# Summing weight blocks of 2048 columns whole behind six items of a head, in place of halves behind eleven

## What was changed

The list of items behind which VectorE makes a sum goes from eleven to six; each sum takes a whole block of 2048 columns and writes one partial sum in place of two. The waits on the sums' counter count blocks.

```diff
-V_AFTER = (1, 2, 4, 5, 7, 8, 10, 11, 13, 14, 15)
+V_AFTER = (1, 4, 7, 10, 12, 15)
...
             if b >= V_RING:
-                e.wait_ge(p_v, 2 * (b - V_RING + 1))
+                e.wait_ge(p_v, b - V_RING + 1)
...
-        e.wait_ge(p_v, 2 * NV)
+        e.wait_ge(p_v, NV)
...
-        def abs_half(i):
-            b, half = divmod(i, 2)
+        def abs_block(b):
             e.wait_ge(v_in[b % V_RING], 16 * (b // V_RING + 1))
-            e.reduce_sum(out=acc_col(V_FIRST + b, half), in_=svr[:, b % V_RING, 1024 * half:1024 * half + 1024],
+            e.reduce_sum(out=acc_col(V_FIRST + b), in_=svr[:, b % V_RING, :],
                          axis=AX, apply_absolute_value=True).then_inc(p_v, 1)
...
-                if i in V_AFTER and pk < 2 * NV:
-                    abs_half(pk)
+                if i in V_AFTER and pk < NV:
+                    abs_block(pk)
                     pk += 1
```

More of the change, by code:

```diff
@@ L871, in dve_prog @@
                     q_copy(h + 1)
-                if i in V_AFTER and pk < 2 * NV:
-                    abs_half(pk)
+                if i in V_AFTER and pk < NV:
+                    abs_block(pk)
                     pk += 1
-        assert pk == 2 * NV
+        assert pk == NV
         weight_scales()
```

## What the kernel has to compute

```python
def _weight_quant(w):
    scale = jnp.clip(jnp.mean(jnp.abs(w)), EPS, None)
    wq = jnp.clip(jnp.round(w / scale), -1.0, 1.0) * scale
    return w + jax.lax.stop_gradient(wq - w)
...
q = x @ w_dq.T @ w_uq.T
kv = x @ w_dkv.T @ w_ukv.T
...
attn = softmax(q k^T * SCALE + causal mask); out = (attn @ v) @ w_out.T
...
gate = _bitlinear(x, w_gate); up = _bitlinear(x, w_up)
return _bitlinear(silu(gate) * up, w_down)
...
x = x + _L0_attn_ref(xn, ...) + _L0_ffn_ref(xn, ...)
```

## Where the time went without the edit

| | before |
|---|---|
| time, median of 3 | 2228.97 us (2228.25 to 2380.0) |
| the profiled execution's own time | 2228.57 us |
| its span on the slowest core | 2227.0 us |
| TensorE, VectorE, ScalarE busy | 2151.2, 1407.2, 1321.8 us |
| VectorE's 160 half sums | 193.4 us, 1209 ns each |
| share of TensorE in the chain that ended last | 84% |

### Its profile

How to read it: one execution, slowest core, us unless ns; L and a number is a source line. 1 busy time by engine, 2 the same in 40 slices (tenths; PEclk the granted TensorE clock), 3 DMA queues, 4 the chain that set the end, 5 groups by cost and what they waited for, 6 DMA issues and landing times.

```text
span 2227.0 us, 41982 instructions; the slowest of 8 cores (2220.4 to 2227.0 us)
## 1 busy us (share of the span) xinstructions
PE 2151.2 (97%) x13596; PEld 1127.5 (51%) x13596; DVE 1407.2 (63%) x2001; ACT 1321.8 (59%) x1603; POOL 114.9 (5%) x218
## 2 busy tenths in 40 slices
PE   4999999999999998999999999999999999999998
PEld 2554445777777774444444444444444444444443
DVE  6974525888888877777777777777764543322221
ACT  4653422778877776777777777777623455322220
POOL 0000000000000000000000000000001000000000
PEclk9999999999999999999999999999999999999999
DMA  9786993989998857999999999999739877965551
GB/s 271 255 222 160 230 266 114 306 300 306 293 313 284 297 180 249 305 309 305 304 307 304 303 307 302 306 303 311 206 79 279 266 270 267 310 220 199 198 206 50
DMA packets 88142, 571.11 MB, mean 256 GB/s; under 512 B 10050, under 2 KB 10050, under 8 KB 25474
## 3 DMA queue, kind: packets, MB, share of 16 engines
q1 hardware_dynamic: 58210, 392.52, 53.2%
q0 software_dynamic: 29728, 175.91, 28.1%
HBM read 547.42 MB, written 48.23 MB: 267 GB/s over the span
## 4 chain that ended last, share of the span: by engine, by line
PE 84%; DMA 6%; DVE 5%; issue 2%; ACT 1%; DVEq 0%; SPq 0%; ACTq 0%; POOLq 0%
PE pp L1245 35%; PE pp L1366 14%; PE pp L1110 7%; PE pp L1081 5%; PE pp L1197 4%; PE pp L1143 4%; PE pp L1147 4%; PE pp L1304 3%; PE pp L1172 3%; DMA aos<-aob 2%; DMA hpair<-hs 2%; PE pp L1170 2%; DVE accTw L680 1%; DMA xr<-xk 1%; PE pp L1375 1%
## 5 line engine op out<-in xcount | busy, mean ns | idle before, releaser
L520 ACT ACTIVATE ptile<-pp 128x512 bf16<-128x512 f32 (+3 forms) x576 | 305.5, 561 | 157.8 <-PE pp L1176 102.6
L1245 PE MATMUL pp<-xqfm,tw 128*128 128x512 f16 x1024 | 241.9, 379 | 0.2 <-issue 0.2
L1245 PE MATMUL pp<-tsum,ws 128*128 128x512 f16 x1024 | 241.9, 379 | 0.0
L1245 PE MATMUL pp<-xqfm,ws 128*128 128x512 f16 x1024 | 231.6, 379 | 0.0
L577 ACT ACTIVATE td2i<-dst,thr 128x2048 int16<-128x2048 f32 x48 | 96.1, 2002 | 210.3 <-PE pp L1366 161.2
L1197 PE MATMUL pp<-vg,ptile 128*128 128x129 bf16 x2112 | 214.2, 220 | 0.3 <-issue 0.2
L680 DVE TENSOR_REDUCE accTw<-svr 128x1 f32<-128x1024 f32 x160 | 193.4, 1209 | 0.0
L1197 PEld LDWEIGHTS pp<-vg,ptile 128*128 128x128 bf16 x2112 | 153.6, 98 | 63.5 <-issue 7.3
L940 DVE TENSOR_SCALAR td<-td2i 128x2048 bf16<-128x2048 int16 x48 | 33.3, 694 | 217.7 <-ACT td2i L577 217.7
L560 ACT ACTIVATE twi<-gst,thr 128x2048 int16<-128x2048 f32 x62 | 124.1, 2002 | 69.3 <-PE pp L1245 69.3
L1366 PE MATMUL pp<-hqa,td 128*128 128x512 bf16 x748 | 163.4, 379 | 1.7 <-DVE hst L1013 1.7
(11 more groups left out here) (182 smaller groups left out, 3419.1 us busy)
## 6 DMA issues: line engine op xcount, KB each, us to landing
gst<-wgt SPq DMA_DIRECT2D x64, 1024.0 KB, 9.1
ust<-wut SPq DMA_DIRECT2D x64, 1024.0 KB, 10.9
dst<-wdt SPq DMA_DIRECT2D x64, 1024.0 KB, 5.7
sgb<-wdt POOLq DMA_DIRECT2D x58, 1024.0 KB, 7.9
svr<-wgt SPq DMA_DIRECT2D x52, 1024.0 KB, 10.0
ssr<-wut POOLq DMA_DIRECT2D x36, 1024.0 KB, 9.8
xr<-xk SPq DMA_DIRECT2D x32, 1024.0 KB, 11.0
hs<-hst POOLq DMA_DIRECT2D x30, 1024.0 KB, 9.1
```

Of the source, the lines that this page charges most:

```text
L520: e.activation(out=ptile[:, n % 4, q0:512], in_=banks[3 + n % 3][:, q0:512], func=AF.Exp, scale=SCALE, bias=EXPB).then_inc(ex_s, 1)
L1245: mm = e.matmul(out=banks[bank_no], lhsT=weights[:, fc, :], rhs=tokens[:, :, fc, :], start=(start and fc == 0), stop=(fc == 7), skip_group ...
```

## Measured

Change in run time: +0.61%.

The ratio of the changed kernel to the kernel before is 1.0061, with a 95% interval of 1.0046 to 1.0076: 0.6% slower, 13.6 us (2241.65 against 2228.02 us). (Ratios and times compared here leave out executions in which a die ran at a lower clock; the plain median of six runs, 2304.43 us, contains three of those.) The profiled execution of the changed kernel has a span of 2242.0 us on its slowest core, against 2227.0 us before.

A forecast was written before the change was run, and what follows sets the result against it. TensorE was taken to bound the kernel. Twelve turns at 0.9 and thirteen heads at 0.4 made 16 us; less 2 given back, written as 2229 + 13 = 2242 us, range 2230 to 2251.

The forecast's parts named there:

- TensorE is the bound and VectorE's saved time is worth nothing: In attention TensorE idles almost only at a head's turn; VectorE's saving of some 0.1 us per block is off the path.
- 2048 columns take 2.3 us: On VectorE, one whole-block sum was estimated at 2.3 us, from 1.21 us a half and 0.47 us for two 128-column sums.
- The term at the turn: At twelve head turns, the long sum behind item 15 delays item 16's copy and what follows; TensorE loses 0.9 us each.
- The term behind item 1: In thirteen heads, the long sum behind item 1 holds item 2's copy, so TensorE waits another 0.4 us for item 4's bank.
- The other whole sums: Deeper in the head, a sum was said to get by with little to spare.
- what was to come back: Earlier token load in the last head and a turn or two losing their old waits: 1 to 2 us given back.
- the 0.78 us wait for the tokens' codes: Sums end in head 13, so the tokens' codes load a head earlier, which saves this wait of 0.78 us.
- sums might wait for data: Upward risk in attention: transfers run near 300 GB/s, and six blocks a head in place of 5.5 could make sums wait.

## Review

### Why the prediction was right

The forecast was 2242 us, 0.6% slower, and the ratio measured is 1.0061, 13.6 us. The main cause is the one it named: two of the six long sums stand, on an engine that works in order, in front of a copy that TensorE waits for: the one behind item 15 of a head's items 0 to 16, and the one behind item 1. With the block behind item 15 summed in two halves and nothing else changed in the rate, a head takes 31.10 us in place of 31.78 us; with the block behind item 1 in halves, 31.41 us; with both in halves 30.76 us, where the kernel before has 30.72 us. So the turn, where one head's result is normalised and the next begins, costs 0.68 us and the start of a head 0.37 us, together the whole 1.06 us a head. The time of the whole kernel does not come back with it: with both in halves it is 1.0025 of the time before, by another wait that is told in the last point below.

- That TensorE is the bound and VectorE's saved time is worth nothing: right (though a head took 30.7 us, not the 29 us that the prediction gave). VectorE is busy 1396.7 us in place of 1407.2 us, and the kernel is slower. The Trainium skill, "Perfetto Trace Analysis", section "Optimizing Scalar/DVE Operations", says that larger operations help if the engine is saturated, and that breaking instructions up may finish work sooner where an engine that isn't saturated causes bubbles on another. The trace agrees with the second: VectorE was busy 63% of the span before, and the halves are the faster form. No run here has VectorE saturated, so none shows the first.
- That 2048 columns take 2.3 us: measured 2.28 us.
- The term at the turn was over-sized: 0.9 us a turn was forecast, 0.68 us measured. The prediction let the copy of item 16, the normalisation and the next head's first copy all slip by the same 1.0 us. The copy did slip, from 0.11 us behind its fill to 1.02 us. The normalisation, which starts with a reciprocal, slipped by 0.70 us only: before the change it started 0.81 us behind the start of that copy, now 0.60 us. Before, it came right behind TensorE's last weighted sum (which ended at 616.66, the reciprocal started at 616.90), and VectorE was free by then. These 0.2 us of slack were overlooked. The place of the wait was off as well: the prediction had the slip come through at the fill of the next head's item 2, where TensorE already waited 0.26 us. That wait is 0.29 us after the change; TensorE lost the time ahead of it, 0.26 us at item 1's fill, which takes the bank of item 16, and 0.28 us at the first weighted sum, which stands behind the normalisation.
- The term behind item 1 was about right: 0.4 us forecast, 0.37 us a head by the run with that block in halves. The other whole sums, behind items 4, 7, 10 and 12, were said to get by; with these four alone left long a head takes 30.76 us, as with no long sum at all, so they cost nothing that shows.
- The sum: twelve turns at 0.68 and thirteen heads at 0.37 make 13.0 us where 16 us were forecast; the traces have 12.1 us for them. Of what was to come back, 1 to 2 us, the traces show 0.6 us on the mean of the cores, in the last head, part of it scatter; the 0.78 us wait for the tokens' codes went as said, but one core of eight had it. The first head, which the forecast left out, is 1.1 us late at its turn: from ScalarE's first exponential it takes 32.8 us, where the kernel before takes 31.6 us and the one with both blocks in halves 31.7 us. An over-sized turn, an omitted first head and a slip of the pen (16 less 2 was carried on as 13) nearly cancelled. That the total is better than its terms is luck.
- That sums might wait for data: VectorE never did after the change, and ScalarE waited 0.9 us for its blocks on the mean of the cores, 1.7 us before. That longer heads ask for data more slowly fits this; it was not tested by itself. The danger was real behind the stall: with six blocks a head and no long sum at all, the kernel takes 1.0027 of the time before, and ScalarE waits there up to 5.5 us for a block while the key and value weights are loaded. Taking the long sums' waits away thus uncovers a second wait, and both are not to be added. Whether the rate of the blocks or the order of the loads brings it is open: with 5.5 blocks a head, as before the change, it stayed (1.0023).

### What to carry to other kernels

On an engine that works in order and has idle time, the length of one background instruction matters more than the sum of them: ask, for each place, which copy stands behind it and when the bound engine wants that copy's buffer. Here a sum of 2.28 us was free behind four items and cost 0.68 us and 0.37 us behind two, and splitting those two alone brings a head back to its old time. And when one stall is taken away, look at the loads again: here ScalarE's wait for its blocks rose from 0.9 to 6.4 us when, at the same six blocks a head, a head went back from 31.78 to 30.76 us.

### What the runs showed of the hardware that was not expected

In the second head of the kernel that makes half sums behind twelve items in place of eleven, on its slowest core, TensorE stood idle for 4.94 us while ScalarE waited for a weight block, and then came back slow: a pair of 128x512 fills took 1.06 us at 429.85 us, where the same pair takes 0.59 us elsewhere. Busy times by stretch (PE, PEld, DVE, ACT, POOL, then the granted clock, the DMA engines' share and GB/s):

```profile
429.00:435.00 6.00, 5.53 (x29) 3.40 (x30) 1.82 (x2) 3.65 (x7) 0.00 (x0) 0.50 1.00 336
```

The granted clock of 0.50 is the lower of its two levels, 1.2 GHz in place of 2.4 GHz. A wait of 5 us on data thus cost the head more than the wait: 38.6 us on that core, 7.9 us over a usual head. As an estimate, half of the 5.53 us that TensorE was busy in that stretch, 2.8 us, is the clock's; with the wait of 4.94 us this makes 7.7 us.

Two queues did not keep two streams apart. On that core SyncE's blocks that were asked for from 388 to 398 us landed 8.2 to 9.9 us later, and those asked for from 402 to 419 us, while GpSimd's queue loaded the key and value weights, 14.5 to 16.9 us later. The Trainium skill, "Trainium Kernel Development and Optimization", section "Key Constraints", says that transfers issued from any engine run on the same 16 DMA engines and interleave; the trace agrees, with the engines' share at 1.01 from 401 to 418 us.
